# The other tile's keys ahead of the last own-tile softmax steps, in a fused block of MoE, attention and MoE on eight cores

## The edit

Only the order of steps changes, on each engine; nothing is computed differently. The rest of the kernel is the same, FILLS too. On TensorE, XT 3 stands ahead of SC 0 3, and KT 1 and QV 1 ahead of PT 0 2 and PV 0 1. On ScalarE the copies XT 3 and KT 1 stand ahead of the exps SC 0 3. On VectorE the statistics LNa 3 stand ahead of the maximum SC 0 2, the normalising LNb 3 ahead of the maximum SC 0 3. On GpSimd the power LNp 3 stands ahead of the subtraction PT 0 1.

```diff
--- before.py
+++ after.py
@@ -71,8 +71,8 @@
     GU 3 1, GU 4 0, GU 4 1, GU 5 0, GU 5 1, TR 0, GU 6 0, GU 6 1, DN 0, TR 1, GU 7 0, TR 2, GU 7 1, DN 1, DN 2, TR 3, GU 8 0,
     DN 3, TR 4, GU 8 1, DN 4, TR 5, GU 9 0, GU 9 1, DN 5, TR 6, GU 10 0, GU 10 1, TR 7, DN 6, GU 11 0, TR 8, DN 7, GU 11 1, TR 9,
     DN 8, GU 12 0, TR 10, DN 9, GU 12 1, TR 11, GU 13 0, DN 10, TR 12, GU 13 1, GU 14 0, GU 14 1, XT 2, DN 11, QV 0, TR 13, KT 0,
-    GU 15 0, GU 15 1, QT 1, QT 0, DN 12, SC 0 0, TR 14, DN 13, SC 0 1, TR 15, DN 14, PT 0 0, DN 15, PT 0 1, SC 0 2, FL 4, SC 0 3,
-    PV 0 0, PT 0 2, XT 3, FL 6, PV 0 1, KT 1, QV 1, PT 0 3, SC 1 0, FL 7, SC 1 1, SC 1 2, SC 1 3, PV 0 2, PT 1 0, PV 0 3, FL 10,
+    GU 15 0, GU 15 1, QT 1, QT 0, DN 12, SC 0 0, TR 14, DN 13, SC 0 1, TR 15, DN 14, PT 0 0, DN 15, PT 0 1, SC 0 2, FL 4, XT 3,
+    SC 0 3, PV 0 0, KT 1, QV 1, FL 6, PT 0 2, PV 0 1, PT 0 3, SC 1 0, FL 7, SC 1 1, SC 1 2, SC 1 3, PV 0 2, PT 1 0, PV 0 3, FL 10,
     PT 1 1, PV 1 0, PT 1 2, PV 1 1, PT 1 3, PV 1 2, FL 12, PV 1 3, AT 0, FL 13, OW 0, AT 1, OW 1, FL 16, XT 4, GU 16 0, RL 1,
     GU 16 1, GU 17 0, GU 17 1, FL 17, R2a 1, GU 18 0, R2b 1 0, GU 18 1, GU 19 0, GU 19 1, GU 20 0, GU 20 1, GU 21 0, TR 16,
     GU 21 1, TR 17, DN 16, DN 17, TR 18, GU 22 0, DN 18, TR 19, GU 22 1, GU 23 0, TR 20, GU 23 1, DN 19, TR 21, DN 20, TR 22,
@@ -82,8 +82,8 @@
     GU 2 1, GU 3 0, W 11, GU 3 1, GU 4 0, W 12, GU 4 1, GU 5 0, WQ, W 13, GU 5 1, W 14, GU 6 0, TR 0, W 15, TR 1, GU 6 1, W 16,
     GU 7 0, GU 7 1, TR 2, W 17, W 18, TR 3, GU 8 0, W 19, TR 4, W 20, W 21, TR 5, GU 8 1, GU 9 0, GU 9 1, TR 6, GU 10 0, TR 7,
     W 22, GU 10 1, TR 8, GU 11 0, TR 9, W 23, GU 11 1, TR 10, GU 12 0, GU 12 1, TR 11, TR 12, GU 13 0, GU 13 1, GU 14 0, XT 2,
-    GU 14 1, QV 0, KT 0, GU 15 0, TR 13, QT 1, QT 0, GU 15 1, TR 14, SC 0 0, TR 15, SC 0 1, PT 0 0, PT 0 1, SC 0 2, SC 0 3,
-    PT 0 2, XT 3, KT 1, PT 0 3, SC 1 0, SC 1 1, PT 1 0, SC 1 2, PT 1 1, SC 1 3, CM 0, PT 1 2, CM 1, PT 1 3, AT 0, AT 1, XT 4,
+    GU 14 1, QV 0, KT 0, GU 15 0, TR 13, QT 1, QT 0, GU 15 1, TR 14, SC 0 0, TR 15, SC 0 1, PT 0 0, PT 0 1, SC 0 2, XT 3,
+    KT 1, SC 0 3, PT 0 2, PT 0 3, SC 1 0, SC 1 1, PT 1 0, SC 1 2, PT 1 1, SC 1 3, CM 0, PT 1 2, CM 1, PT 1 3, AT 0, AT 1, XT 4,
     GU 16 0, GU 16 1, RL 1, GU 17 0, GU 17 1, R2a 1, GU 18 0, GU 18 1, GU 19 0, GU 19 1, GU 20 0, TR 16, GU 20 1, GU 21 0, TR 17,
     GU 21 1, TR 18, TR 19, GU 22 0, GU 22 1, GU 23 0, TR 20, GU 23 1, TR 21, TR 22, TR 23""")
 DVE_STEPS = steps("""
@@ -92,15 +92,15 @@
     R2d 0, R2e 0, R2f 0, R2g 0, GU 4 0, GU 4 1, GU 5 0, GU 5 1, CW 2, TR 0, GU 6 0, TR 1, R2h 0, WL 13, CW 3, TR 2, GU 6 1,
     GU 7 0, GU 7 1, TR 3, GU 8 0, WL 17, TR 4, GU 8 1, TR 5, GU 9 0, TR 6, GU 9 1, GU 10 0, TR 7, CW 9, WL 19, TR 8, GU 10 1,
     CW 10, TR 9, GU 11 0, GU 11 1, TR 10, GU 12 0, GU 12 1, CW 12, TR 11, XA 0, LNa 2, GU 13 0, LNe 2, LNb 2, GU 13 1, XT 2,
-    TR 12, GU 14 0, GU 14 1, CW 14, KT 0, QV 0, TR 13, GU 15 0, SC 0 0, GU 15 1, TR 14, SC 0 1, TR 15, XA 1, SC 0 2, SC 0 3,
-    LNa 3, LNe 3, PV 0 0, LNb 3, XT 3, PV 0 1, KT 1, QV 1, SC 1 0, SC 1 1, PV 0 2, SC 1 2, SC 1 3, PT 1 0, PV 0 3, PT 1 1,
+    TR 12, GU 14 0, GU 14 1, CW 14, KT 0, QV 0, TR 13, GU 15 0, SC 0 0, GU 15 1, TR 14, SC 0 1, TR 15, XA 1, LNa 3,
+    LNe 3, SC 0 2, LNb 3, SC 0 3, XT 3, PV 0 0, KT 1, QV 1, PV 0 1, SC 1 0, SC 1 1, PV 0 2, SC 1 2, SC 1 3, PT 1 0, PV 0 3, PT 1 1,
     PV 1 0, PT 1 2, PV 1 1, PT 1 3, NO 0, PV 1 2, PV 1 3, NO 1, OW, LNa 4, LNb 4, XT 4, LNe 4, RL 1, R1a 1, GU 16 0, R1b 1,
     GU 16 1, R1c 1, R1d 1, R1e 1, R1f 1, GU 17 0, GU 17 1, R2b 1 0, GU 18 0, R2x 1 0, GU 18 1, R2c 1, GU 19 0, R2d 1, R2e 1,
     GU 19 1, R2f 1, R2g 1, CW 16, GU 20 0, CW 17, TR 16, GU 20 1, GU 21 0, TR 17, CW 18, TR 18, CW 19, CW 20, GU 21 1, R2h 1,
     CW 21, TR 19, GU 22 0, GU 22 1, GU 23 0, TR 20, CW 22, TR 21, GU 23 1, TR 22, TR 23, XA 2""")
 POOL_STEPS = steps("""
     PADS, LNp 0, GW, LNp 1, WL 2, CONST, WL 6, WL 8, WL 9, WL 10, CW 0, CW 1, WL 11, WL 12, WL 14, WL 15, WL 16, WL 18, WL 20,
-    WL 21, WL 22, ATC, WQ, WL 23, LNp 2, QV 0, PT 0 0, PT 0 1, LNp 3, PT 0 2, QV 1, CS 0, PT 0 3, CS 1, CM 0, XA 0, CM 1, LNp 4,
+    WL 21, WL 22, ATC, WQ, WL 23, LNp 2, QV 0, PT 0 0, LNp 3, PT 0 1, PT 0 2, QV 1, CS 0, PT 0 3, CS 1, CM 0, XA 0, CM 1, LNp 4,
     CW 23""")
 JOBS = ("XT", "RL", "R2a", "R2b", "QV", "KT", "QT", "SC", "PT", "PV", "AT")
 JOB_BANKS = 3
```

## The computation

```python
# x is (4, 256, 256), float32
x = x + 0.5 * ffn(layernorm(x))
x = x + attn(layernorm(x))
x = x + 0.5 * ffn(layernorm(x))

def attn(x):                                 # 16 heads of 16, one shared key and value head
    q = (x @ Wq).reshape(B, T, 16, 16)
    k, v = x @ Wk, x @ Wv
    scores = einsum('bihd,bjd->bhij', q, k) / sqrt(16)
    scores = where(causal, scores, -inf)
    p = softmax(scores)
    return einsum('bhij,bjd->bihd', p, v).reshape(B, T, C) @ Wo + bo

def ffn(x):                                  # 32 experts of width 96, computed densely
    logits = x @ gate_weight.T
    # softmax, the 8 largest probabilities, the last 4 of them rerouted by a similarity matrix
    for wgu, wd, cw in experts:
        g, u = split(x @ wgu.T)
        y = y + (silu(g) * u) @ wd.T * cw[:, None]
    return y
```

## Baseline

| | |
|---|---|
| median of 3 executions | 147.41 us |
| lowest | 147.01 us |
| span of the profiled execution, slowest core | 145.3 us |
| spans of the 8 cores | 144.1 to 145.3 us |
| PE busy | 127.5 us (88%) |
| PEld busy (weight load) | 110.3 us (76%) |
| DVE busy | 92.0 us (63%) |
| ACT busy | 72.1 us (50%) |
| POOL busy | 50.2 us (35%) |

### Profiler output for the unedited kernel

One profiled execution on the slowest core, in us unless ns is written; L12 is line 12 of the kernel. 1 busy time (PEld: TensorE's weight loads), 2 busy tenths in 40 slices (PEclk: granted clock), 3 DMA queues, 4 the chain that ended last, 5 costly groups with the idle time before them and its releaser, 6 DMA issues.

```text
span 145.3 us, 2467 instructions; the slowest of 8 cores (144.1 to 145.3 us)
## 1 busy us (share of the span) xinstructions
PE 127.5 (88%) x829; PEld 110.3 (76%) x829; DVE 92.0 (63%) x252; ACT 72.1 (50%) x166; POOL 50.2 (35%) x66
## 2 busy tenths in 40 slices
PE   0499997759989999999999985999877999999982
PEld 0239766659889999899998954967543989899982
DVE  0366999996698338957664355147755679848541
ACT  3236795386557525343255986338611554333420
POOL 6124298429995905930020064204400200000020
PEclk9999999999999999999999998555799999999999
DMA  3999999999200000000000000000000000000001
GB/s 67 260 287 291 279 351 308 300 364 332 74 0 7 0 0 0 0 5 0 2 0 0 5 0 0 2 0 5 0 0 0 2 5 0 0 0 0 5 0 36
DMA packets 4812, 10.84 MB, mean 75 GB/s; under 512 B 960, under 2 KB 1472, under 8 KB 4800
## 3 DMA queue, kind: packets, MB, share of 16 engines
q1 hardware_dynamic: 4800, 10.69, 23.5%
HBM read 10.55 MB, written 0.13 MB: 74 GB/s over the span
## 4 chain that ended last, share of the span: by engine, by line
PE 65%; DVE 20%; issue 6%; ACT 4%; DMA 2%; POOL 1%; DVEq 0%; ACTq 0%
PE gu L738 27%; PE dn L738 20%; PE job L738 7%; PE tr L834 6%; DVE w_lo L651 3%; PE job L898 2%; DVE ht_lo L679 2%; DMA x<-x_in 2%; ACT ht_hi L416 2%; PE job L778 1%; DVE h L288 1%; DVE slot L606 1%; DVE prod L612 1%; DVE cand L618 1%; PE tr L738 1%
## 5 line engine op out<-in xcount | busy, mean ns | idle before, releaser
L738 PE MATMUL gu<-w_hi,xt_hi 128*128 128x384 f32 x96 | 34.5, 360 | 4.0 <-DVE h L670 1.5
L376 POOL TENSOR_TENSOR w_lo<-raw,w_hi 128x768 fp32r<-128x768 f32 x15 | 30.1, 2031 | 13.0 <-ACT w_hi L416 13.0
L738 PE MATMUL gu<-w_lo,xt_hi 128*128 128x384 f32 x96 | 32.3, 337 | 0.0
L738 PE MATMUL gu<-w_hi,xt_lo 128*128 128x384 f32 x96 | 24.8, 339 | 0.0
L416 ACT ACTIVATE ht_hi<-tr 128x384 fp32r<-128x384 f32 x24 | 11.8, 491 | 22.6 <-PE tr L834 22.6
L738 PEld LDWEIGHTS gu<-w_hi,xt_hi 128*128 128x128 f32 x96 | 18.1, 188 | 5.2 <-issue 4.9
L679 DVE TENSOR_TENSOR ht_lo<-tr,ht_hi 128x384 fp32r<-128x384 f32 x24 | 13.3, 555 | 12.9 <-ACT ht_hi L416 12.8
L416 ACT ACTIVATE w_hi<-raw 128x768 fp32r<-128x768 f32 x24 | 19.7, 839 | 1.4 <-DMA raw<-weights 1.4
L738 PE MATMUL dn<-w_hi,ht_hi 128*128 128x256 f32 x72 | 19.2, 296 | 0.0
L738 PEld LDWEIGHTS gu<-w_lo,xt_hi 128*128 128x128 f32 x96 | 18.1, 189 | 0.0
L738 PE MATMUL dn<-w_lo,ht_hi 128*128 128x256 f32 x72 | 18.0, 280 | 0.0
(11 more groups left out here) (156 smaller groups left out, 201.8 us busy)
## 6 DMA issues: line engine op xcount, KB each, us to landing
raw<-weights SPq DMA_DIRECT2D x24, 384.0 KB, 11.0
raw_qvk<-qvk_w SPq DMA_DIRECT2D x1, 400.0 KB, 11.5
x<-x_in SPq DMA_DIRECT2D x2, 128.0 KB, 4.5
wo_sb<-wo SPq DMA_DIRECT2D x1, 256.0 KB, 13.4
bo_sb<-bo SPq DMA_DIRECT2D x1, 128.0 KB, 14.4
out_x<-x SPq DMA_DIRECT2D x1, 128.0 KB, 1.7
sim_bd<-sim SPq DMA_DIRECT2D x4, 4.0 KB, 5.1
gate_raw<-gate_t SPq DMA_DIRECT2D x1, 32.0 KB, 6.0
```

The source lines that it names most:

```text
L376: V.tensor_tensor(w_lo[:, c, :], raw[:, c, :], w_hi[:, c, :].bitcast(f32), ALU.subtract)\
L738: return nc.tensor.matmul(out_, lhs, rhs, start=start, stop=stop, **kw)
```

## A guess before measuring

The prediction took a chain of small steps over four engines, then TensorE at half clock, as the bound; some 2.5 us later exps less about 0.7 us of clock gave 1.8 us more, 149.2 us, 8 in 10 between 146.2 and 151.2.

## On the chip

Run time went up by 2.1%.

The changed kernel takes 150.5 us against 147.36 us before (medians of four executions each; the first three of before have the median 147.41). The ratio is 1.0214 (95% interval 1.0188 to 1.0241), so it is 3.1 us slower, and whether that is more or less than 2% lies within the interval. The profiled execution spans 148.5 us on its slowest core, core 2, against 145.3 us.

A forecast was written before the change was run, and what follows sets the result against it.

The forecast's parts named there:

- The bank that the values take: Attention, TensorE: values take the bank of the own tile's last scores, whose exps follow the keys' copy; four exps 1.14 us.
- The maximum ahead of the low part: VectorE, other tile's transposes: the low part, 0.42 us, stands behind a 0.69 us maximum and ends near 89.2, not 90.26.
- The normalising: VectorE, other tile's norm: starting right after the residual sum, it should move from 88.41 us to about 86.2.
- The half clock: TensorE at 1.2 GHz in the attention: this period may end a little earlier, returning about 0.7 us.
- the rival: Clock theory, set against the order theory in the experiments: 17.07 us at half clock instead of 13.65 costs the time; no chance given.
- the line: Keys, copy, exps, values, PT 0 2 and PT 0 3 in sequence, 7.1 us; other tile's exps some 2.5 us later.
- The case that the prediction held likeliest: Whole kernel: time within 2% of before, chance 0.74; slower by over 2% had 0.20, faster by over 2% 0.06.

## Afterwards

### Why the prediction was right on the direction and too small

**The main cause.** The change is slower because it strings the last own-tile softmax steps and the other tile's keys and values on one line, in which each step waits for the one ahead. The stretch from the other tile's residual sum to its first scores grew from 9.73 to 12.55 us (median of the cores), and what follows kept its length (17.45 and 17.54 us up to the transposes of the last norm, then 34.28 and 34.30 us). Three things lengthen that line: a wait for a PSUM bank ahead of the values, a low part that stands behind a maximum, and a normalising that takes 1.16 us instead of 0.41 us. With the exps put ahead of the keys' copy, the low part ahead of the maximum and GpSimd's subtraction behind the normalising, all at once, the stretch is 9.62 us and the kernel takes 1.0003 times the time of before, instead of 1.0214 times. Each alone shortened the stretch by 1.76, 1.63 and 0.95 us, which is more than the 2.93 us of all three together, so the single figures can't be added. The early keys gain nothing even then, because two steps of the own tile, 1.3 us, now stand behind them (last paragraph).

**The bank that the values take: right.** The prediction said that with three banks in rotation the values' matmuls take the bank of the own tile's last scores, and that ScalarE takes the exps of these only after the keys' copy, so that TensorE waits. It waits 1.49 us there. With the exps put ahead of the keys' copy, and nothing else changed, that wait was gone, the stretch was 1.76 us shorter, and the ratio fell from 1.0214 to 1.0091. It is the largest single term.

**The maximum ahead of the low part: right in kind.** The prediction put the low part behind the maximum of the own tile's last scores. The keys take the bank of the transposes, which is free only once VectorE has subtracted their low part, and that stands behind a maximum of 0.69 us. TensorE waits 0.81 us. With low part and maximum exchanged the stretch was 1.63 us shorter, more than the wait, because the keys then ran before the clock fell.

**The normalising: missed.** The prediction moved it ahead with its old 0.41 us. It took 1.16 us, from 86.22 to 87.38 us, and GpSimd's subtraction ran from 86.09 to 87.24 us beside it. When the subtraction was made to wait for the normalising, this took 0.41 us again and the stretch was 0.95 us shorter. The Trainium skill, page "SBUF — State Buffer", section "Who interferes with whom", states that `tensor_scalar` on VectorE in a two-port mode and a GpSimd instruction exclude each other for a whole instruction, and that whoever is first wins. The trace agrees in the order: GpSimd began 0.13 us earlier, and VectorE ended behind it. It ended only 0.14 us behind, though, and not its own 0.41 us, which a full exclusion would give by the recorded times; that stays open, as spans of GpSimd are rough, and no view shows the mode. The same section states that `tensor_reduce` never contends on trn2; that agrees too, as in the kernel before a maximum at 85.11 us kept its 0.69 us beside the subtractions:

```profile
84.34 2.29 POOL L399 TENSOR_TENSOR p_lo<-p_all,p_hi 128x512 f16<-128x512 f32 x2 [8.54 <-ACT p_hi L416]
...
85.11 0.69 DVE L705 TENSOR_REDUCE neg_max<-job 128x4 f32<-128x512 f32 x1 [0.81 <-PE job L738]
...
89.15 1.16 POOL L399 TENSOR_TENSOR p_lo<-p_all,p_hi 128x512 f16<-128x512 f32 x1 [0.85 <-ACT p_hi L416]
```

The normalising ran at 88.41 us then, between two subtractions; the early place put it under one.

**The half clock: missed.** The prediction gave back 0.7 us because TensorE's half clock (1.2 instead of 2.4 GHz) would end earlier, a term for which it had no row. It ended later, after 17.07 us instead of 13.65 us on seven of eight cores. This cost little: the core that had 13.65 us spanned 147.8 us, within the 147.2 to 148.5 us of the others, and the stretch behind the first scores of the other tile was 17.31 us there and 17.45 to 17.70 us elsewhere. And with only the exps put ahead of the keys' copy every core was back at 13.65 us, and the kernel still took 1.0091 times the time of before. So the rival, that the longer half clock takes the time, falls. What can count is when the clock falls. In the kernel with the low part exchanged, one core's clock fell 4.43 us behind the residual sum, ahead of the keys, and its stretch was 11.96 us; on the others it fell after 5.55 to 6.02 us, and the stretch was 10.91 to 11.03 us. It doesn't count everywhere: with all three edits, falls after 4.44 to 6.02 us left the stretch at 9.58 to 9.63 us, and only one after 3.00 us made it 10.39. This is read across cores; no run set the moment of the fall.

**The sum.** The forecast was 2.5 us for the line less 0.7 us for the clock, 1.8 us, and 149.2 us. Measured are about 3.0 us for the line (the other tile's first exps at 98.56 instead of 95.58 us) and nothing given back: 3.1 us, and 150.5 us. The missing 1.3 us are thus about 0.5 us in the line, 0.7 us of clock that never came back, and some 0.1 us that the longer half clock cost (17.54 against 17.45 us behind the first scores). The line itself hides two errors of opposite sign. It began 0.6 us later than forecast (low part done at 89.8 instead of 89.2 us, by the longer normalising), and from the keys to the first scores it took 6.6 us (89.86 to 96.49 us) instead of 7.1 us. So the first scores came within 0.2 us of their forecast of 96.3 us, by luck in part; some 0.2 us more were lost in the forecast's own sum, where a delay of 2.7 us (96.3 less 93.6 us) is carried on as 2.5 us. The case that the prediction held likeliest was a change within 2%; the measured one is 2.14%, with an interval that reaches to both sides of 2%.

**What the early norm is worth.** Alone, in the old order of TensorE and ScalarE, it made the stretch 0.43 us longer, 10.16 instead of 9.73 us. With all three edits the normalising begins 2.3 us after the residual sum instead of 4.5, and the stretch still has its old length. The lead shrinks on the way: the keys start 4.2 us after the residual sum instead of 6.0, the values 6.0 instead of 7.3, as TensorE still waits 0.94 us ahead of them for the exps that hold their bank, and the first scores are no earlier at all. The rest is spent because the transposes of the own tile's exps and a P V sum, 0.97 and 0.33 us in that trace, now stand behind the values, at half clock; the old order ran them ahead of the keys, in the time in which TensorE waited for the norm. That is read from the chains; a kernel that has both the early keys and these steps in their old place wasn't tried.

### What to carry to other kernels

When a step moves ahead in fixed lists of several engines, write down for each moved step which buffer it now inherits and who frees it, and where that freeing stands in its own engine's list: here a copy that stood ahead of four exps cost 1.8 us. Check which instructions of VectorE and GpSimd will newly run side by side; the duration in the old trace holds only for the old neighbours. And a gap on an engine is not free to remove if other work was already filling it.

### What the runs showed of the hardware

A VectorE `tensor_scalar` of 128x256 float32 took 0.41 us alone and 1.16 us when a GpSimd subtraction of 1.15 us had begun 0.13 us earlier; the trace books the added 0.75 us as busy time of VectorE, not as idle time, so no view of waits shows it.

The time at half clock came in two lengths only, 13.65 and 17.07 us, on every core of every profiled execution here. The clock stayed at half while TensorE was busy 3.00 of 3.00 us in three stretches one after the other (93 to 102 us in the changed kernel). Cores of one execution differed: in the kernel with the low part ahead of the maximum, one core's clock fell 4.43 us behind its residual sum (at 87.10 us) and another's 5.96 us behind (at 90.07 us).
